# A graph layer's edge rows as three bf16 parts in two sub-blocks of six, with more counted sub-blocks and fewer gather slots

### Which function is being tuned?

```python
h   = maximum(layernorm(x), 0)
agg_src  = segment_sum(h[src], dst)        # sum of source rows per node
agg_edge = segment_sum(edge_attr, dst)     # sum of edge rows per node
out = x + relu(concat([h, agg_src, agg_edge], 1) @ W.T + b)
```

### What does the change do?

In sub-blocks 1 and 4 of every six, VectorE takes the FP32 edge rows apart by two subtractions (the rows less their upper 16 bits give `second`, and `second` less its upper 16 bits gives `third`), and the five FP32 products become fifteen bf16 products: with the upper halves of `edge_rows`, of `second`, and with `third`, each against the upper half of `hot`. The upper halves are read with a stride of two bf16 elements. There is one `second` and one `third`; VectorE fills them two sub-blocks ahead. The counted sub-blocks of the steps go from 3, 2, 3, 2, ... (65 in all) to 2, 3, 3, 2, 3, 3, ... (69 by the line of the diff: nine steps of two, seventeen of three), so the gathered ones go from 91 to 87. The gather slots go from five to four, and the prologue's buffers for the split of h, which lie in them, from three to two.

```diff
--- before.py
+++ after.py
@@ -54,7 +54,7 @@
 SPS = 6
 STEPS = E // SUB // SPS
 SUBS = STEPS * SPS
-COUNTED = tuple(3 - i % 2 for i in range(STEPS))
+COUNTED = tuple(2 + (i % 3 > 0) for i in range(STEPS))
 ORDER = {3: (0, 3, 1, 4, 2, 5), 2: (2, 0, 3, 1, 4, 5)}
 CT = max(COUNTED) * J
 TILES = [k * J for k in COUNTED]
@@ -81,11 +81,12 @@
 SUB_MID, SUB_SLACK = 200, 55
 
 ESLOTS = 5
-GSLOTS = 5
+GSLOTS = 4
+SPLIT_AT = (1, 4)
 HOTS = 5
 HOTS_AHEAD = 4
 CHOTS = 5
-SPLITS = 3
+SPLITS = 2
 TURN = 4
 assert TURN * TURNS >= NT
 APPLY_FROM, APPLY_TO = 2, (SPS - 1) * J
@@ -131,6 +132,8 @@
         gather_idx = sb("gather_idx", [P, GATHERS, J], I32)
         hot = sb("hot", [P, HOTS, J, WIN], FP32)
         hot_code = sb("hot_code", [P, CHOTS, 2 * HALF], BF16)
+        second = sb("second", [P, J * F], FP32)
+        third = sb("third", [P, J * F], BF16)
         hot_lo = sb("hot_lo", [P, CHOTS, P], BF16)
         rel_t = sb("rel_t", [P, ROWS * TPR], FP32)
         code_t = sb("code_t", [P, ROWS * TPR], FP32)
@@ -213,6 +216,7 @@
         idx_in = [sem(f"idx_in{k}") for k in range(2)]
         rows_in = [sem(f"rows_in{k}") for k in range(GSLOTS)]
         falls_ready, offs_ready = sem("falls_ready"), sem("offs_ready")
+        second_ready, third_ready = sem("second_ready"), sem("third_ready")
         hot_ready, subs_done = sem("hot_ready"), sem("subs_done")
         chot_ready, counted, cleared, copied, joined = (sem(n) for n in ("chot_ready", "counted", "cleared", "copied", "joined"))
         applied, subs_added, apply_added = sem("applied"), sem("subs_added"), sem("apply_added")
@@ -274,6 +278,14 @@
             i, p = n // SPS, n % SPS
             return GATHER0[i] + sum(s >= COUNTED[i] for s in ORDER[COUNTED[i]][0:p])
         gather_at = [n for n in range(SUBS) if sub_at(n)[1]]
+
+        def taken_apart(n):
+
+            return n % SPS in SPLIT_AT
+
+        def apart_before(n):
+
+            return sum(taken_apart(m) for m in range(n))
 
         def tile_off(words, c):
 
@@ -614,8 +626,8 @@
                 dve.tensor_copy(packed[:, :, 0], tiles[:, :, 0])
                 link(dve.tensor_tensor(offs, tiles, tiles[:, :, 0:1].to_broadcast([1, STEPS, SPS * J]), ALU.subtract))
                 for k, n in enumerate(TILES):
-                    if k < 2:
-                        dve.tensor_scalar(offs_far[:, 0, k::2], offs[:, k::2, n - 1], float(NC[n] - CW - SLACK), None, ALU.subtract)
+                    if k < 3:
+                        dve.tensor_scalar(offs_far[:, 0, k::3], offs[:, k::3, n - 1], float(NC[n] - CW - SLACK), None, ALU.subtract)
                 dve.tensor_scalar(offs_far[:, 1, :], offs[:, :, (SPS - 1) * J], float(SUB_MID), SLACK / SUB_SLACK,
                                   ALU.subtract, ALU.mult)
                 dve.scalar_tensor_tensor(out=part_packed[:, :, 1], in0=offs[:, :, 2 * J], scalar=256.0, in1=offs[:, :, J],
@@ -724,6 +736,16 @@
                     dve.tensor_tensor(hot[:, n % HOTS, :, :], rel_t[:, s * J:(s + 1) * J].unsqueeze(2).to_broadcast([P, J, WIN]),
                                       iota_f[:, :].unsqueeze(1).to_broadcast([P, J, WIN]), ALU.is_equal).then_inc(hot_ready, 1)
 
+                def take_apart(n):
+
+                    s, rows = apart_before(n), edge_rows[:, n % ESLOTS, :]
+                    dve.wait_ge(edges_in[n % ESLOTS], 16 * (n // ESLOTS + 1))
+                    if s > 0:
+                        dve.wait_ge(subs_done, n - SPS // 2 + 1)
+                    dve.tensor_tensor(second[:, :], rows, top(rows), ALU.subtract).then_inc(second_ready, 1)
+                    dve.wait_ge(second_ready, s + 1)
+                    dve.tensor_tensor(third[:, :], second[:, :], top(second[:, :]), ALU.subtract).then_inc(third_ready, 1)
+
                 def count_hot(k):
 
                     if k >= CHOTS:
@@ -772,6 +794,7 @@
                     sub_hot(n)
                 for k in range(CHOTS):
                     count_hot(k)
+                take_apart(SPLIT_AT[0])
                 def words_of(i):
 
                     subs = (*bases(packed[0:1, i, 0:1], N - 1, "it is an edge's dst, which names a node"),
@@ -795,6 +818,8 @@
                             words_next = words_of(i + 1)
                         add_sub(n, nc.s_assert_within(sub_base(sub_words, ORDER[COUNTED[i]][p]), 0, N - 1,
                                                       skip_runtime_bounds_check_because="it is an edge's dst"))
+                        if n + 2 < SUBS and taken_apart(n + 2):
+                            take_apart(n + 2)
                         if n + HOTS_AHEAD < SUBS:
                             sub_hot(n + HOTS_AHEAD)
                     if i % 2 == 1:
@@ -933,6 +958,14 @@
 
                 def edge_product(n, j):
 
+                    if taken_apart(n):
+                        if j == 0:
+                            pe.wait_ge(third_ready, apart_before(n) + 1)
+                        cols = slice(j * F, (j + 1) * F)
+                        for m, part in enumerate((top(edge_rows[:, n % ESLOTS, cols]), top(second[:, cols]), third[:, cols])):
+                            product = pe.matmul(win_ps[:, n % 2, 0:WIN], part, top(hot[:, n % HOTS, j, :]),
+                                                start=j == 0 and m == 0, stop=j == J - 1 and m == 2)
+                        return product
                     return pe.matmul(win_ps[:, n % 2, 0:WIN], edge_rows[:, n % ESLOTS, j * F:(j + 1) * F], hot[:, n % HOTS, j, :],
                                      start=j == 0, stop=j == J - 1)
 
```

### What does the profiler show before the change?

The page is one execution under the profiler, slowest core; times in us unless marked ns, Lnnn a source line. Parts: engine busy times, 40 slices in busy tenths (PEclk is TensorE's granted clock), DMA queues, the critical chain, the costliest instruction groups (busy, mean ns, idle before and its releaser), DMA issues.

```text
span 686.9 us, 22405 instructions
## 1 busy us (share of the span) xinstructions
PE 575.5 (84%) x7786; PEld 533.9 (78%) x7786; DVE 402.8 (59%) x1494; ACT 309.2 (45%) x440; POOL 462.6 (67%) x473
## 2 busy tenths in 40 slices
PE   1001799999899999999999999999998999999986
PEld 1001688888888888988889888898897988988886
DVE  7995455646546466466564664655746566465327
ACT  2764534535445445353454444544535435353300
POOL 7400777777777777777777777777777777777500
PEclk9999999999999999999999999999999999999999
DMA  9234665565555565555565655556656555555266
GB/s 242 53 125 165 195 168 160 172 170 162 174 160 171 155 177 172 159 166 173 167 164 170 176 178 159 172 162 177 169 158 173 172 165 169 171 159 172 67 197 178
DMA packets 79135, 113.28 MB, mean 165 GB/s; under 512 B 23575, under 2 KB 50047, under 8 KB 79019
## 3 DMA queue, kind: packets, MB, share of 16 engines
q1 hardware_dynamic: 56645, 65.85, 31.3%
q0 software_dynamic: 21904, 44.88, 24.7%
q10 hardware_dynamic: 470, 1.06, 0.6%
HBM read 103.75 MB, written 8.00 MB: 163 GB/s over the span
## 4 chain that ended last, share of the span: by engine, by line
PE 42%; POOL 16%; issue 10%; DVE 10%; ACT 9%; DMA 6%; DVEq 5%; ACTq 1%; SPq 0%; POOLq 0%
POOL gathered L430 16%; PE apply_ps L969 15%; PE win_ps L936 13%; PE count_ps L954 8%; ACT counts L525 5%; ACT counts L510 3%; PE win_ps L942 3%; DVEq L738 3%; DMA gathered<-h_table,gather_idx 2%; DVE counts L766 2%; DMA h<-x 2%; DMA parts<-x 1%; PE turn_ps L875 1%; DVE gathered L654 1%; DVE stats L562 1%
## 5 line engine op out<-in xcount | busy, mean ns | idle before, releaser
L430 POOL DMA_INDIRECT gathered<-h_table,gather_idx x455 | 440.7, 968 | 172.0 <-issue 168.1
L525 ACT CAST counts<-count_ps 128x600 f32 (+1 forms) x325 | 231.2, 712 | 316.2 <-PE count_ps L954 304.2
L969 PE MATMUL apply_ps<-counts,parts 128*128 128x140 bf16 (+1 forms) x3822 | 291.9, 215 | 18.8 <-ACT counts L525 9.5
L969 PEld LDWEIGHTS apply_ps<-counts,parts 128*128 128x128 bf16 x3822 | 244.6, 100 | 45.5 <-issue 14.7
L936 PE MATMUL win_ps<-hot,edge_rows 128*128 128x64 f32 x1560 | 252.4, 278 | 12.8 <-DMA edge_rows<-edge_attr 12.8
L936 PEld LDWEIGHTS win_ps<-hot,edge_rows 128*128 128x128 f32 x1560 | 215.7, 194 | 15.8 <-issue 13.3
L766 DVE TENSOR_TENSOR counts<-counts,count_ps 128x50 f32 x299 | 112.3, 376 | 186.5 <-ACT counts L525 170.2
L954 PE MATMUL count_ps<-hot_code,hot_lo 128*128 128x325 bf16 x650 | 146.2, 307 | 17.7 <-DVE counts L766 15.1
L733 DVE TENSOR_SCALAR hot_code<-iota_h,code_t 128x650 bf16<-128x650 f16 x325 | 131.3, 404 | 0.0
L732 DVE TENSOR_SCALAR hot_lo<-iota_h,lo_t 128x128 bf16<-128x128 f16 x325 | 84.4, 260 | 2.2 <-PE count_ps L954 2.2
L942 PE MATMUL win_ps<-hot,gathered 128*128 128x64 bf16 x1365 | 77.0, 193 | 5.6 <-DMA gathered<-h_table,gather_idx 5.6
(11 more groups left out here) (93 smaller groups left out, 200.9 us busy)
## 6 DMA issues: line engine op xcount, KB each, us to landing
edge_rows<-edge_attr SPq DMA_DIRECT2D x156, 320.0 KB
gathered<-h_table,gather_idx POOLq DMA_INDIRECT x455
h_table<-parts SPq DMA_DIRECT2D x5, 768.0 KB
out<-h SPq DMA_DIRECT2D x12, 256.0 KB
h<-x SPq DMA_DIRECT2D x5, 512.0 KB, 10.3
h_table<-parts SPq DMA_DIRECT2D x1, 576.0 KB
edge_rows<-dst ACTq DMA_DIRECT2D x1, 390.0 KB
edge_rows<-src ACTq DMA_DIRECT2D x1, 390.0 KB
```

The lines of the kernel that those rows point to most:

```text
L430: pool.indirect_dma_start(gathered[:, slot, j, :], None, h_dram, bass.IndirectOffsetOnAxis(ap=gather_idx[:, g, j:j + 1], axis=0)).then_inc ...
L525: act.copy(o.rearrange("p (a q) w -> p a q w", a=2), count_ps[:, 2 * (k % 2):2 * (k % 2) + 2, 0:HALF].rearrange("p a (q w) -> p a q w", w= ...
L969: last = pe.matmul(apply_ps[:, 0:n], parts[:, m // PARTS, m % PARTS, :], counts[:, i % 2, m // PARTS, 0:n], start=m == 0, stop=m == NT * P ...
```

### How long did it take before?

| what | before |
|---|---|
| median of three runs | 690.62 us |
| profiled execution, its own time and its span | 688.7 and 686.9 us |
| PE busy (share of the span) | 575.5 us (84%) |
| PEld (weight loads) | 533.9 us (78%) |
| DVE (VectorE) | 402.8 us (59%) |
| ACT (ScalarE) | 309.2 us (45%) |
| POOL (GpSimd) | 462.6 us (67%) |
| granted TensorE clock | 0.997 |
| PE busy in 78 to 330 us, 470 to 651 us | 231.87 of 252.00, 168.26 of 181.00 us |
| indirect DMAs of `gathered` | 455, 968 ns each on POOL |

### What was expected?

The prediction took TensorE and GpSimd both to bound the loop. TensorE's work -11 us, gather waits -6 and late joins +8 made about -9 us, so 681 us, range 664 to 697 us.

### What happened to the run time?

New time over old: 1.0481, so slower.

The changed kernel took 723.84 us (median of four runs, 723.26 to 726.24) against 690.79 us of the kernel before on the same chip: 4.8% slower, ratio 1.0481 with a 95% interval of 1.0456 to 1.0507. The prediction was 681 us, faster.

A forecast was written before the change was run, and what follows sets the result against it.

The forecast's parts named there:

- GpSimd and TensorE both bound the loop: In the loop: TensorE busy about 93%, GpSimd's 455 gathers about 570 us; both must fall, GpSimd losing 20 gathers, 25 us.
- Fifteen bf16 products save half a microsecond over five FP32 ones: On TensorE, if strided weights load as fast as contiguous ones: 52 sub-blocks save about 0.5 us each, 26 us.
- TensorE's work falls by 11 us and 6 us of waits for gathers go: On TensorE: product savings less four more counted sub-blocks give about -11 us; some 6 us of gather waits go too.
- A subtraction takes about 0.8 us: On VectorE: 640 elements take about 0.8 us, so 104 subtractions add some 83 us to its 403 us.
- A block of subtractions holds TensorE up for about half a microsecond: Joins behind VectorE's blocks of 1.6 to 2 us come late where three sub-blocks are counted; 8 us taken.
- The strongest way to the other side: Strided weight loads slow, joins late in both blocks of a step: saving gone, about 700 us; any slower result 0.18.

### Why was the prediction wrong?

The prediction was 681 us, the measured time 723.84 us. The main cause: of the two blocks of subtractions that VectorE runs in each step, the one at the end of the third sub-block stands right behind VectorE's register loads, so that for about 5 us no tile of counts is joined (5.2 us in a step shown, 2.8 before), TensorE stands still for 1 to 2.9 us once a step (for a join, or for `third`), and after several of these pauses runs at half clock for some 3 us. With this block alone the kernel took 736.6 us, with the other block alone 696.1 us, with the same work on TensorE: its place costs 40 us (in the two profiled executions, 42 us apart, 32 us of TensorE's idle time and 10 us of its busy time at a lower clock). With no subtractions in the loop, all else of the change kept, it took 675.7 us.

Point by point:

- *GpSimd and TensorE both bound the loop, and the fewer gathers take GpSimd out of the way.* The second half held in part: after the change GpSimd waited 36.7 us for free slots, but much of that comes from the slower TensorE, as without the subtractions it waited 5.8 us. As a gain it was small: with the new counts alone (fewer gathers, FP32 products) the kernel took 704.4 us, 14.8 us more than before, and TensorE's idle time was only 2.1 us less.
- *Fifteen bf16 products save half a microsecond over five FP32 ones in each of 52 sub-blocks, 26 us, if strided weights load fast.* It held (its rows, 1.06 and 0.45 us, even gave 0.61 us): strided weights took 102 ns, contiguous ones 100, FP32 ones 196 a record. The Trainium skill ("TensorE: Matmul & The Clock Gate", section "Weight-path perf modes — Fast Weight Load (FWL) and DoubleRow") says that the fast load is taken for 128 weights that aren't FP32, in chunks that may be packed or strided; the trace agrees, as 102 ns with the stride is as fast as 100 without. The kernel without subtractions in the loop (675.7 us) is 28.8 us below the one with the new counts alone, which has the FP32 products and five slots; that is 0.55 us a sub-block.
- *TensorE's work falls by 11 us and 6 us of waits for gathers go, -17 us.* The sum came out near, its terms did not, and that is luck: without subtractions the kernel was 14 us faster than before (689.6 us on the same chip). TensorE's busy time fell by 18.5 us (575.5 to 557.0), while its idle time grew by 4.4 us; its waits ahead of products for gathered rows were 9.0 us over the whole span instead of 5.6.
- *A subtraction takes about 0.8 us, and 104 of them add some 83 us to VectorE.* It held: 0.82 us, 85.7 us in all. The Trainium skill ("VectorE: DVE Perf Modes", section "The TRN2 errata — SBUF-src ops pay a fixed extra latency per instruction") has (N + 151) / 0.96 ns for an FP32 addition of two tensors, which makes 824 ns for 640 elements as an estimate; the trace has 821 and 826 for these subtractions.
- *A block of subtractions holds TensorE up for about half a microsecond where three sub-blocks are counted; 8 us in all.* This is the step that failed. The subtractions cost 48 us. In the profiled executions, 51.6 us apart, TensorE's idle time is 36.5 us longer with them than without (29.3 us more of waits for joins, 8.2 of waits for `third`), and its busy time 15.1 us, at a lower clock. Half a microsecond was reckoned for the block by itself, with nothing for what stands ahead of it in VectorE's queue. The trace of the kernel before already had the row: VectorE idle 29.8 us ahead of 19 sums, up to 2.1 us each, which the profile called "issue". In a step of that kernel its queue loaded registers in this time, and the join behind the loads kept TensorE waiting for 0.54 us, so there was no slack left for a block of 1.7 us; in a step of the kernel after TensorE waited 2.93 us.
- *Nothing was reckoned for the clock.* The mean granted clock fell from 0.997 to 0.971, 21 us of full-speed time against 2; 7 us are left without the subtractions (0.989 over 672.8 us). So the pauses are paid twice, once as idle time and once in slower products behind them. Some 8 of the 21 us aren't the late block's: they stand at the loop's start, where the clock was 0.55 from 83 to 102 us with the other block alone too.
- *The strongest way to the other side was slow strided loads and late joins in both blocks.* The weight loads weren't slow, and one of the two blocks made the joins late: with the other alone TensorE waited 19.9 us for joins, against 17.5 us with no subtractions.

Not settled: how much the register loads and the subtractions do each by themselves. When the register loads were moved two sub-blocks on, the wait for joins fell from 46.8 to 25.0 us, which is on the side of the two acting together, but the loads then delayed the sums (31.0 us of waits), and the time stayed at 722.8 us. A place where neither happens wasn't tried.

### What carries over to other kernels?

An engine's share of busy time doesn't tell what a new block on it costs: VectorE was busy for 59%, and the same two subtractions cost, as an estimate, 4 to 7 us at one place and 40 us more at another. (With the block at the first place alone the kernel took 696.1 us, against 675.7 with none; of these 20.4 us the FP32 products, back in 26 sub-blocks, make 13 to 16 at 0.5 to 0.6 us each.) Before putting work into an in-order queue, read there what already stands in the row, register loads too, and how long the engine that waits for the next result in that queue can go without it. An idle time marked "issue" ahead of an instruction is not free time.

### What did the runs show of the hardware?

Register loads of VectorE from SBUF are slow beside its small instructions: after the change 309 to 1203 ns for one, 529 in the median of 78, three to a step, against 374 ns for a join. In a step of the kernel before, the sum behind them found VectorE idle for 1.54 us. TensorE's granted clock fell to its lower level right after a pause of 0.98 us (the change with the counted sub-blocks as before: the pause ended at 162.3 us, and the clock was 0.50 from 162.8 to 166.0) and yet stayed up after others of 2.5 us (after the change, at 257 and 397 us). So the length of the one pause ahead of it doesn't tell whether the clock falls; what does was not worked out. In the middle of the loop it came back within 3 to 7 us. Weights read with a stride of two bf16 elements cost TensorE nothing extra, 102 against 100 ns.
